# A graph network's kernel: turns by products in the plan, mixing layers by pairs of tiles, and a filler product in the third message stage

**Trace summary.** How to read it: one execution, slowest core, us unless ns; L and a number is a source line. 1 busy time by engine, 2 the same in 40 slices (tenths; PEclk the granted TensorE clock), 3 DMA queues, 4 the chain that set the end, 5 groups by cost and what they waited for, 6 DMA issues and landing times. The chain is left out here.

```text
span 4925.1 us, 72874 instructions
## 1 busy us (share of the span) xinstructions
PE 4107.5 (83%) x20881; PEld 3374.2 (69%) x20882; DVE 2728.7 (55%) x8806; ACT 2479.2 (50%) x6813; POOL 1587.4 (32%) x1544
## 2 busy tenths in 40 slices
PE   9579999999998698988689998649936888888794
PEld 8568879879787477774467775349935666656793
DVE  2263272452632688884478886553354777767324
ACT  2343444534433699982489995213245555533222
POOL 0000000000000677760277772106517666610241
PEclk9789999999999899998899998659965666679797
DMA  5420000000001655541265554272266555522513
GB/s 145 126 86 11 19 10 1 19 10 1 19 6 30 162 152 150 144 120 39 78 155 146 147 151 103 61 227 70 62 150 170 148 146 145 146 57 64 181 36 90
DMA packets 260947, 465.88 MB, mean 95 GB/s; under 512 B 66637, under 2 KB 190471, under 8 KB 260110
## 3 DMA queue, kind: packets, MB, share of 16 engines
q1 hardware_dynamic: 172546, 258.16, 19.8%
q0 software_dynamic: 88064, 203.60, 16.1%
HBM read 400.72 MB, written 60.67 MB: 94 GB/s over the span
## 5 line engine op out<-in xcount | busy, mean ns | idle before, releaser
L667 POOL DMA_INDIRECT msg_rows<-tab_d,msg_cur x1296 | 1277.1, 985 | 1877.4 <-DVE msg_cur L143 1375.8
L943 PE MATMUL msg_agp<-msg_rows,msg_oh 125*125 125x261 f32 (+2 forms) x2592 | 819.3, 443 | 65.0 <-DVE ga_acc L819 52.5
L943 PEld LDWEIGHTS msg_agp<-msg_rows,msg_oh 125*125 125x125 f32 x2592 | 520.0, 213 | 201.3 <-DVE ga_acc L819 95.6
L896 PE MATMUL msg_zp<-g_xr,msg_oht 127*125 x1728 | 504.1, 395 | 91.7 <-ACT msg_oht L1013 69.5
L1004 ACT ACTIVATE msg_oh<-msg_dist,c_ones 125x125 f32<-125x125 f32 x1296 | 493.8, 387 | 0.0
L1000 ACT ACTIVATE msg_dist<-c_iota,c_rel 125x125 f32<-125x125 f32 x1296 | 493.6, 387 | 0.0
L896 PEld LDWEIGHTS msg_zp<-g_xr,msg_oht 127*125 127x125 f32 x1728 | 305.5, 189 | 147.2 <-issue 97.8
L819 DVE TENSOR_TENSOR gv_acc<-gv_acc,msg_agp 125x261 f32 (+1 forms) x864 | 359.9, 417 | 26.2 <-PE msg_agp L943 8.6
L1292 PE MATMUL mix_pb<-mix_ht,mix_w 128*128 128x125 f32 x3200 | 373.5, 275 | 0.0
L1301 PE MATMUL mix_pc<-mix_w,mix_ut 128*125 128x256 f32 x1600 | 361.8, 380 | 7.0 <-ACT mix_ut L1433 7.0
L1292 PEld LDWEIGHTS mix_pb<-mix_ht,mix_w 128*128 128x128 f32 x3200 | 365.7, 192 | 0.4
(11 more groups left out here) (556 smaller groups left out, 7550.7 us busy)
## 6 DMA issues: line engine op xcount, KB each, us to landing
msg_oht<-rel_d SPq DMA_DIRECT2D x81, 875.0 KB
msg_rows<-tab_d,msg_cur POOLq DMA_INDIRECT x1296
pl_raw<-in_edge_attr SPq DMA_DIRECT2D x25, 448.0 KB
msg_pens<-pen_d SPq DMA_DIRECT2D x270, 31.2 KB
msg_oht<-rel_d SPq DMA_DIRECT2D x81, 101.6 KB
mix_w<-in_L_mix_W SPq DMA_DIRECT2D x8, 1024.0 KB
m0w_wr<-in_L_ffn_w SPq DMA_DIRECT2D x16, 512.0 KB
m0w_w2r<-in_L_ffn_w SPq DMA_DIRECT2D x16, 512.0 KB
```

Of the source, the lines that this page charges most:

```text
L667: nc.gpsimd.indirect_dma_start(out=rows_all[:, q, k, :], out_offset=None, in_=table, in_offset=bass.IndirectOffsetOnAxis(ap=cur[:, q, k:k ...
L896: last = nc.tensor.matmul(z, hots, d_t, start=True, stop=by_vector(k // 2))
L943: nc.tensor.matmul(agp[:, sum_bank(u, k), 0:AW], oh[:, u % RB, k, :], rows[:, u % RB, k, 0:AW], start=True, stop=True).then_inc(summed.sem, 1)
```

**Starting point.**

- median of 3 runs: 4931.6 us (4924.03 to 4937.75)
- the profiled execution: 4926.91 us, its span 4925.1 us
- mean granted clock of PE: 0.866
- busy, share of the span: PE 83%, PEld 69%, DVE 55%, ACT 50%, POOL 32%
- transfers: 465.88 MB, mean 95 GB/s

**Reference program.**

```python
edge_attr = edge_attr_64 @ W_e                    # per edge, 8 heads
e = leaky_relu(eh[src] + ee + et[dst])            # third message stage
a = exp(e - e_max[dst]) / denom[dst]
rst = segment_sum(ft[src] * a, dst)

for i in range(4):                                # mixer of layer 0
    h = layernorm(x, ln1_g[i], ln1_b[i])
    q = softmax(split(h @ Wq[i]) * s, axis=-1)    # 8 heads of 32
    k = softmax(split(h @ Wk[i]) * s, axis=-2)    # over all nodes
    v = split(h @ Wv[i])
    x = x + (q @ (k^T v)) @ Wo[i] + bo[i]
    h = layernorm(x, ln2_g[i], ln2_b[i])
    x = x + gelu(h @ W1[i] + b1[i]) @ W2[i] + b2[i]
```

**Change tried.** It has three parts.

1. In the plan, `turn` makes each turn by a product with the identity (start and stop both set) where it was a transpose.
2. In the third message stage, behind each aggregate PE runs one more product, of the identity with 256 columns of a constant, into a bank that nobody reads (432 products in all, line 946 of the changed kernel); the scores of all groups use one bank, so the first score of group g waits until DVE has read those of group g-1.
3. `mix_layers` is written by pairs of tiles (NP = 13; the last has one tile). The projection of the values is gone: the context is summed from the exponentials of the keys and the normalised rows themselves, which stay in the upper half of `kv`; behind the sums the 256 x 256 result is divided, turned (four transposes), given the layer's gain and bias by ACT, multiplied with Wv (four products of 128 columns), masked by DVE and multiplied with Wo as before. A layer begins with the keys of all tiles alone; the queries' products run between the context's. Turns, copies, exponentials and the softmax's operations take two tiles in one instruction; the up products take 250 columns with one weight load. The turns of the next layer's first two pairs are placed ahead of the last pair's down products, and ACT's normalisations for them (`lead`) ahead of the last root. The last layer leaves out the statistics for a layer that does not exist.

```diff
@@ plan_steps
-                        last = nc.tensor.transpose(pt[b][:, k, :], raw[:, g % RAWS, 2 * j:2 * j + 2, :].rearrange("p a f -> p (a f)"), c.ident[0:P, 0:P])
+                        last = nc.tensor.matmul(pt[b][:, k, :], raw[:, g % RAWS, 2 * j:2 * j + 2, :].rearrange("p a f -> p (a f)"), c.ident[0:P, 0:P], start=True, stop=True)
@@ messages, third call
-                            pe.wait_ge(z_used.sem, z_used.at(g - 2))
-                        last = nc.tensor.matmul(zp[:, u % 3, k * heads:(k + 1) * heads], hots, d_t, start=True, stop=True)
+                            pe.wait_ge(z_used.sem, z_used.at(g))
+                        last = nc.tensor.matmul(zp[:, 0, k * heads:(k + 1) * heads], hots, d_t, start=True, stop=True)
...
                     nc.tensor.matmul(agp[:, sum_bank(u, k), 0:AW], oh[:, u % RB, k, :], rows[:, u % RB, k, 0:AW], start=True, stop=True).then_inc(summed.sem, 1)
+                    if not one:
+                        nc.tensor.matmul(zp[:, 1, 0:D], c.ident[0:P, 0:P], c.iota[0:P, 0:D], start=True, stop=True)
@@ mix_layers, PE
-                    turn(0, 0, q)
-                    for t in range(NT):
-                        if t + 1 < NT:
-                            turn(0, t + 1, q)
-                        project_tile(t)
-                    for t in range(QF):
-                        turn_q(t)
+                    for p in range(NP):
+                        if 2 <= p + 2 < NP:
+                            turn(l, 0, p + 2)
+                        keys(p)
+                    queries(0)
                     pe.wait_ge(kmax_ready.sem, at(kmax_ready, l, 1))
...
-                    for t in range(NT):
-                        context(t)
-                        if QG + t < NT:
-                            turn_q(QG + t)
+                    for p in range(NP):
+                        if p + 2 < NP:
+                            queries(p + 2)
+                        context(p)
+                        if 1 <= p < NP - 1:
+                            turn_q(p - 1)
+                    turn_q(NP - 2)
...
+                    for j in range(2):
+                        for i in range(2):
+                            last = nc.tensor.matmul(pb[3][:, j * 128:(j + 1) * 128], wp[:, 2, i, j * 128:(j + 1) * 128], hct[:, i, j * 128:(j + 1) * 128], start=(i == 0), stop=(i == 1))
+                    last.then_inc(values_done.sem, 1)
...
+                    for p in range(NP):
+                        if p + 2 < NP:
+                            turn(l, 1, p + 2)
+                        if p + 1 < NP:
+                            up_pair(p + 1)
+                        if p == NP - 1 and l + 1 < LAYERS:
+                            for near in range(2):
+                                turn(l + 1, 0, near)
+                        for t in tiles(p):
+                            down_tile(t)
@@ mix_layers, ACT
+                    for p in range(NP):
+                        for t in tiles(p + 4) if p + 4 < NP else ():
+                            normalise(l, 0, t)
+                        if p + 2 < NP:
+                            turn_out(l, 0, p + 2)
+                        take_k(p)
+                    for p in range(NP + 1):
+                        if p < NP:
+                            exp_q(p)
+                            exp_k(p)
+                        if 2 <= p:
+                            take_q(p - 2)
...
+                    if l + 1 < LAYERS:
+                        lead(l + 1)
+                        root(0, 1, at(var_ready, l, 6))
@@ mix_layers, DVE
+                    for p in range(NP):
+                        if p + 2 < NP:
+                            turn_out(l, 0, p + 2)
+                        raise_k(p)
...
+                    for p in range(NP + 1):
+                        if p < NP:
+                            shift_q(p)
+                        if p == 1:
+                            dve.wait_ge(kmax_spread.sem, at(kmax_spread, l, 1))
+                            shift_k(0)
+                        if 1 <= p < NP:
+                            shift_k(p)
+                        if p >= 1:
+                            weigh_q(p - 1)
```

More of the change, by code:

```diff
@@ L1127, in mix_layers @@
         off = st.sb("off", [P, 2, NT])
-        pa = [st.ps(f"pa{j}", [128, 2, P]) for j in range(2)]
+        pa = [st.ps(f"pa{j}", [128, 512]) for j in range(2)]
         pb = [st.ps(f"pb{j}", [128, 512]) for j in range(4)]
@@ L1246, in project_tile @@
-                    def project_tile(t):
-                        wait_half(pe, l, 0, t)
-                        if t >= 2:
-                            pe.wait_ge(q_shifted.sem, at(q_shifted, l, t - 1))
-                            pe.wait_ge(kv_taken.sem, at(kv_taken, l, t - 1))
-                        apart(pe, order)
[L1252 to L1256, removed]
-                        last.then_inc(kv_done.sem, 1)
@@ new lines, in keys, with queries @@
+                        last.then_inc(k_done.sem, 1)
+                    def queries(p):
+                        if p >= 2:
+                            pe.wait_ge(q_shifted.sem, at(q_shifted, l, p - 1))
+                            apart(pe, order)
+                        for t in tiles(p):
+                            for kc in range(2):
+                                last = nc.tensor.matmul(pb[2 + p % 2][0:P, (t % 2) * D:(t % 2 + 1) * D], qts[:, kc, t * P:(t + 1) * P], wp[:, 0, kc, :], start=(kc == 0), stop=(kc == 1))
+                        last.then_inc(q_done.sem, 1)
@@ new lines, in turn_q @@
+                    def turn_q(p):
+                        pe.wait_ge(q_ready.sem, at(q_ready, l, p + 1))
+                        if p >= 2:
+                            pe.wait_ge(q_taken.sem, at(q_taken, l, p - 1))
+                        apart(pe, order)
+                        n = size(p)
+                        for j in range(2):
+                            for t in tiles(p):
+                                last = nc.tensor.transpose(pa[p % 2][:, (j * n + t % 2) * P:(j * n + t % 2 + 1) * P],
+                                                           qs[:, p % QR, (t % 2) * D + j * 128:(t % 2) * D + (j + 1) * 128], c.ident[0:P, 0:P])
+                        last.then_inc(q_turned.sem, 1)
@@ L1273, in context @@
+                    def context(p):
+                        pe.wait_ge(k_exp.sem, at(k_exp, l, p + 1))
+                        for t in tiles(p):
+                            for j in range(2):
+                                last = nc.tensor.matmul(pb[j][:, 0:D + 1], kv[:, t, j * 128:(j + 1) * 128], kv[:, t, D:2 * D + 1], start=(t == 0), stop=(t == NT - 1))
+                        if p == NP - 1:
                             last.then_inc(ctx_done.sem, 1)
@@ new lines, in turn_out @@
+                def turn_out(l, i, p):
+                    if p % 2 == 0:
+                        return
+                    dve.wait_ge(turned.sem, at(turned, l, i * NP + p + 1))
+                    n = size(p) * P
+                    for j in range(2):
+                        to = (qts[:, j, cols(p)], ht[:, p % 2, j, 0:n])[i]
+                        last = nc.vector.tensor_scalar(to, pa[1][:, j * n:(j + 1) * n], gb[:, i, 0, j:j + 1], gb[:, i, 1, j:j + 1], ALU.mult, ALU.add)
+                    last.then_inc(half_v.sem, 1)
```

438 lines of the change are left out of this document (206 added, 232 removed).

**Predicted.** PE was taken to bound the plan's loop, at half-speed clock, and was almost never idle in the layers' long stretches. 11 - 130 - 62 = -181 from the profiled 4926.9 gave 4745.9, against the median 4750; range 4690 to 4825.

**After the run.** New time over old: 0.9623, so faster.

The changed kernel takes 4746.1 us (median of 4 runs, 4741.4 to 4752.4), the kernel before 4934.4 beside it; the ratio is 0.9623, with an interval of 0.9604 to 0.9642. The forecast was 4750. The profiled execution of the changed kernel took 4752.4 us, 174.5 less than that of before (4926.9), where the sum of the prediction was -181.

A forecast was written before the change was run, and what follows sets the result against it.

The forecast's parts named there:

- Turns by products: In the plan, each turn becomes two passes instead of one record: +11 us, between -28 and +38.
- to rise two thirds of the way there: Plan's thirty turn sets ahead of L521: clock rises at L516, so 20 sets cost +17 us and 10 give -7.
- Layers by pairs: Four mixing layers: -33.7 us each, less one -4.7, taken as -130, with bounds of -100 and -150.
- 2 for ACT's late root: Keys of each mixing layer: 2 us added because queued key copies wait for ACT's last root and PE's third pair for them.
- the third rival: Mixing layers: DVE and ACT bound the pairs, adding 0.7 us per query pair and 0.4 per key pair; 4801 us, 13%.
- Third message stage: Filler products raise the clock there, so a group takes 21.5 us: 26 x 2.42 = -62 us.
- the second stage's example: Third message stage: with wide passes between, it takes the second message stage's 21.5 us a group, at clock 0.98.
- lower bound of -91: Third message stage: the most it could gain, -91 us, with groups at POOL's 20.4 us.
- a filler at 1.2 GHz: Third message stage: clock stays low, PE takes 39.4 us a group, +403 us, 5211 us in all; 5%.
- a filler that gives nothing: Third message stage: clock rises, but aggregates wait behind fillers and DVE behind them; 4808 us, 12%.
- The plan at full clock from the first rounds: Plan: products in place of transposes raise the clock at once, -28 us instead of +11; 4707 us, 12%.
- The 0.86 that the prediction reads for the first 161 us: The clock granted to PE in the kernel before's first 161 us, read as 0.86, where 1.00 is 2.4 GHz.

The follow-up runs named there:

- the first run here: The changed kernel with the plan's turns as transposes again, all else as changed: 4725.0 us, ratio 0.9588.

**Why the prediction was right.**

The mechanisms of the two large parts were right, and with them the size of the gain. That the time came out within 4 us of the forecast is luck: two of its terms were off by 16 and 26 us, two more were not in it, and they cancelled.

*Turns by products*: +27.5 measured for +11. The prices were right (3.38 and 1.79 us a round, for 3.27 and 1.73), and so was that the rounds behind L521 hold the clock. What failed is the step "to rise two thirds of the way there": in this execution the clock did not come up at L516 but at L521. These rows end with the starts of the first and the last product, in the changed kernel and in the run without the message stage's filler:

```profile
L489 PE MATMUL pl_eo<-pl_w,pl_rt x400: 182/260/370, 16.1 to 162.7; 128*125 128x16 f32 x134
```

```profile
L489 PE MATMUL pl_eo<-pl_w,pl_rt x400: 181/260/370, 15.8 to 150.1; 128*125 128x16 f32 x134
```

Six profiles have this plan of products unchanged: in two the clock rose near L516 and the end came at 150.1 and 147.6 us (no filler; POOL slower), 12 to 15 behind that of the kernel before and so near the +11; in four it did not, and the end came at 162.7, 162.6, 166.1 and 166.9. With transposes alone it came at 135.2, 126.8 and 138.5. The earliest of the six is later than the latest of these three: the edit was a loss in every one. Which of the two courses an execution takes was not to be forecast from these rows.

*Layers by pairs*: -156 (1309.6 to 1153.5) for -130. In the third layer the stretches agree: keys 27.0 (forecast 29.5), queries and context 50.8 (52), the end 8.6 (7.5), feed-forward and gap 177.4 for 188.6, -11.2 (-10.7); in all -37 for -33.7. What failed is that I priced both kernels at full clock. Behind its first 7 to 8 us, which are at half speed in both, the mixer of before has some 78 us at half speed, in ten places of the trace; that of after has some 20, in two places, both at a context's end. A pass at half speed takes twice as long, so the difference is worth up to 29 us, as much as the missing 26. That is an estimate from the recorded clock; only one run bears on it, the one with all fillers, where the two places were filled and the mixer became 8.3 us shorter. Of the "2 for ACT's late root" there is one wait: PE stands 1.29 us at 881.28, ahead of the third pair's turns, where ACT has just made the root (880.31) and the normalisations behind it. The dependent steps of the third rival did not come: pairs ran at PE's price.

*Third message stage*: -63.0 for -62 (the prediction's 26 x 2.42 is 62.9), 21.50 us a group as forecast, by the mechanism named (the clock). But the reason for the 21.5 was not the second stage's example; POOL's gathers are the floor, 1.03 + 0.30 us each, 21.3 a group. I read 20.4 because I spread the 109.1 us of "issue" over all 425 gathers, while in the kernel before some of their gaps stand under the wait for PE (79.7 us); where POOL hardly waits, the gap is 0.30 each. The lower bound of -91 was out of reach.

*Not in the sum*: the stage behind the first message stage, +7.1, through the clock; and +10 in all from six other stretches that were not changed, about 1 to 3 us each, for which no run shows a cause. So 27.5 - 156.1 - 63.0 + 7.1 + 10.0 = -174.5.

*Rivals*: a filler at 1.2 GHz and a filler that gives nothing fell with the 21.50 us and with the run without it; pairs bound by DVE and ACT fell with 3.89 us a pair. The plan at full clock from the first rounds came for 3.4 us and was lost behind L501. The 0.86 that the prediction reads for the first 161 us is too high (last section); the time of a pass, on which its terms rest, is not touched by that. The Trainium skill's statement (TensorE: Matmul & The Clock Gate, Part 4: PE-mode transpose) that full clock does not engage for transpose mode is not settled here: transposes with half a filler a round held the clock for 87 us in the run with all fillers; without fillers, but with the small products of each round, they lost it after 17 us in the kernel before and after 10 in the run with the pairs alone, and held it for 27, to the loop's end, in the first run here; products in their place held it for 37 to 55, to the loop's end, in all six. The Trainium skill's rule on transposes instead of matmuls (Perfetto Trace Analysis, Transposes) was right for this kernel, by 21 us in the medians.

**What to carry to other kernels.**

Price work that PE bounds at both of its clocks, on both sides of the change: a stage whose products alternate with waits can gain more from a product that nobody reads than from less work, and a filler is worth its time only at the places where the clock would fall, and where PE has room. Once the clock is held, look for what ends the stage next (here POOL's gathers, and a load with too few buffers), before adding more. Replacing one-pass transposes by two-pass products was a poor filler here: behind L521 it held the clock in six profiles of six, where transposes alone did in one of three, and the plan still ended later, since every turn pays for it.

**What I had not expected.**

A stage with the same instructions on every engine took between 202.7 and 218.7 us from one profile to the next, and the plan of products ended between 147.6 and 166.9, because the clock came up at one place or another. And a single wait of 1.49 us in a loop at full clock was followed by 54 us of half-speed rounds. So a difference of less than some 20 us (my estimate from these two spreads) between two versions of this kernel says little about an edit unless the stage itself is read from the trace.

And one column misled me: in these traces PEclk reads 1.00 up to the first change of the clock that is recorded, whatever the clock was. In the kernel before, a window of the rounds that took 2.41 us says so:

```profile
20.00:24.00 4.00, 4.00 (x21) 4.00 (x22) 3.65 (x9) 1.34 (x3) 0.00 (x0) 1.00 0.44 123
```

Those are the same turns and products that take 1.26 us a round from 101.86 us on the earlier trace rows, so the 0.86 of the first 161 us is too high, and there the clock is better read from the time of a pass.
